# Layer 1's experts in chunks of 1024 tokens and 23 padded tiles, where they had 512 and 15

## The chip, the cores and the metric

The kernel runs on one core of one Trainium2 chip. The core has five engines that run their own instruction streams and wait for one another on semaphores: TensorE (PE, its weight loads listed as PEld), VectorE (DVE), ScalarE (ACT), GpSimd (POOL) and SyncE (SP). DMA queues are fed by SP, POOL and ACT. The metric is device time in microseconds (us) of the whole program; lower is better.

## The reference

Four layers follow one another; each is a recurrence over 512 time steps and then a feed-forward part, added to x (8 sequences of 512 tokens, 256 wide). The change is in the second layer, "layer 1": a gated recurrence whose state at each step is the input of a mixture of 8 experts.

```python
def step(h, xs):                       # 512 steps, state 8 x 256
    z = sigmoid(xzt + h @ U_z + vz)
    r = sigmoid(xrt + h @ U_r + vr)
    hh = tanh(xht + r * h @ U + vh)
    h_new = (1.0 - z) * h + z * hh
...
probs = softmax(xm @ Wg)               # xm: the 4096 states, 8 experts
topk_p, topk_i = top_k(probs, 2)
for e in range(8):                     # on the tokens sent to e
    ye = relu(xs @ W1[e] + b1[e]) @ W2[e] + b2[e]
...                                    # each token: sum of its two, times probs
x = x + out
```

## The kernel before, in words

`layer1` writes all engines' streams out in full. Its time is cut into slots of `SLOT` = 64 steps. The states of a slot make a chunk of 512 tokens (8 sequences x 64 steps); the chunk goes through the experts in the slots after it, while the recurrence goes on. A chunk's 1024 token-expert pairs are sorted by expert into tiles of 128 rows; since each expert's rows are padded to whole tiles, up to 7 tiles are added: `NTILE` = 8 + 7 = 15. There are 8 chunks, so 120 tiles, and every tile is computed, full or not.

For chunk g, step by step:
- Slot g: each 16 steps DVE copies the states into `stage` (L1317).
- Slot g+1, the route: PE multiplies by the gate weights (`score`, L975); DVE subtracts the maximum (L1147, L1148); ACT takes the exponential (L1111); DVE normalizes, finds the two best experts (MAX8, FIND_INDEX8) and writes masks; PE turns the 4 blocks of tokens (`turn`, L989; ACT copies them out, L1099) and ranks the pairs (`rank`); DVE computes where each row goes (`goes`, L1199) and which expert each tile has.
- POOL then sends the rows to DRAM with 8 scatters (`dispatch`, L900), and gathers each tile's weights, 1.2 MB (`weights`, L887), into one of three buffers; the gather for tile m waits until tile m-3 is finished (`y_done`).
- SP loads each tile's rows (`load`, L849) and stores its result (L861). SP is in order: the first two loads of a chunk stand behind the last store of the chunk before.
- From step `FIRST`/2 = 22 of slot g+1 to step 21 of slot g+2 the tiles run on PE: two transposes (`take`, L997), eight matmuls up (L1008), four down (L1018); ACT applies relu (L1092), DVE adds the bias (`finish`, L1218).
- When all are stored, POOL gathers the results back with 8 gathers (`collect`, L914); in its stream they stand behind the next chunk's third weights. DVE waits for all 8 (`got_in`), weighs them by the probabilities (`gate`, L1225, at steps 33 to 36 of slot g+2), PE turns them (`back`, steps 35 to 38) and DVE adds them to x (L1232).

The order is set by a small planner. A step has two halves, and a position `pos` counts halves: after the r and z products (even) and after the third product (odd). `fixed` holds the items with a set position. The others (`stream`) are dealt out evenly by cost over one slot, 0.22 of a step's share to the even half, 0.78 to the odd one. All engines follow that order, and each is in order: an instruction that waits holds up the recurrence's instructions behind it. Two more slots (8 and 9) run without a recurrence: the tail.

One PSUM buffer, `misc`, holds in turn the scores, turned blocks, ranks and taken rows; `misc_free` makes PE wait until the last user's data is read.

Of the kernel before, what the change touches and what calls it, by code (L numbers as in the profile page):

```python
# [694 lines left out]
def layer1(nc, sem, xT, ident, condT, W, U, C, bias, Wg, experts, gathers):  # L695

    STEPS = 16
    COLS = STEPS * B
    SLOT = 64
    CHUNK = SLOT * B  # L700
# [11 lines left out]
    AT_W2, AT_B1, AT_B2, WIDTH = KC * H, KC * H + HC * D, KC * H + HC * D + HC, KC * H + HC * D + HC + D  # L712
    FIRST = 2 * 22
    POS = 2 * SLOT

    fixed = {1: [("score", 0)], 16: [("rank", 0)]}
    for t in range(CT):
        fixed.setdefault(2 * (4 + t) + 1, []).append(("turn", t))  # L720
        fixed.setdefault(2 * (35 + t) + 1, []).append(("back", t))
# [36 lines left out]
    for slot in range(NCH + 2):  # L758
        for pos in range(POS):
            for g, item in items_at(slot, pos):  # L760
                if item[0] in ("score", "rank", "turn", "take", "back"):
                    used_before[g, item] = previous
                    previous = g, item

    with ExitStack() as ctx:
# [27 lines left out]
        stage = [sb(f"stage{j}", [P, KC, CHUNK]) for j in range(2)]  # L793
        scores, prob, row = sb("scores", [P, CT, E]), sb("prob", [P, CT, E]), sb("row", [P, 3, CT])
        top = [sb(f"top{j}", [P, CT, 8]) for j in range(2)]
# [35 lines left out]
        @block.sync  # L831
        def _(sp):
            sp.dma_start(cond_sb[:], chunks(condT)).then_inc(loaded, 16)
            for g in range(NG):
                sp.dma_start(u[:, g], chunks(U[g])).then_inc(loaded, 16)
                sp.dma_start(w[:, g], chunks(W[g])).then_inc(loaded, 16)
                sp.dma_start(c_w[:, g], chunks(C[g])).then_inc(loaded, 16)
                sp.dma_start(bias_row[:, g], bias[g].unsqueeze(0).broadcast_to([3 * THIRD, D])).then_inc(loaded, 16)
            sp.dma_start(wg[:], chunks(Wg)).then_inc(f_loaded, 16)
            sp.wait_ge(zero_ready, 1)  # L840
            for j in range(2):
                sp.dma_start(xe[j].rearrange("(n p) d -> p n d", p=P),
                             zeros[:].unsqueeze(1).broadcast_to([P, NTILE, D])).then_inc(zeroed, 16)
            for g in range(NCH):
                def load(n):
                    m = g * NTILE + n
                    if m >= 2:
                        sp.wait_ge(turned, m - 1)
                    sp.dma_start(rows[m % 2][:], xe[g % 2][n * P:(n + 1) * P, :]).then_inc(rows_in[m % 2], 16)  # L849

                sp.wait_ge(sent, (g + 1) * PAIRS * 16)
                if g >= 2:
                    sp.wait_ge(got_in, (g - 1) * PAIRS * 16)
                load(0)
                load(1)
                for n in range(NTILE):
                    m = g * NTILE + n
                    if n + 2 < NTILE:
                        load(n + 2)
                    sp.wait_ge(y_done, m + 1)  # L860
                    sp.dma_start(ye[g % 2][n * P:(n + 1) * P, :], y[:, m % 2]).then_inc(stored[m % 2], 16)  # L861
# [70 lines left out]
        def _(pe):  # L932
# [36 lines left out]

            def score(g):  # L970
                pe.wait_ge(c_ready, (g + 1) * (SLOT // STEPS))
                misc_free(g, "score", 0)
                for t in range(CT):
                    for k in range(KC):
                        last = nc.tensor.matmul(misc[:, 0, t * E:(t + 1) * E], stage[g % 2][:, k, t * P:(t + 1) * P],  # L975
                                                wg[:, k, :], start=(k == 0), stop=(k == KC - 1))
                last.then_inc(scores_pre, 1)

# [52 lines left out]
            def ffn(slot, pos):  # L1031
                for g, item in items_at(slot, pos):
                    kind = item[0]
                    if kind == "score":
                        score(g)
# [50 lines left out]
        def _(act):  # L1086
# [15 lines left out]
            def ffn(slot, pos):  # L1102
                for g, item in items_at(slot, pos):
                    if item[0] == "up" and item[3] == KC - 1:
                        relu(g, item[1], item[2])
                    if item[0] == "turn":
                        turn(g, item[1])
                if pos == 5 and 0 <= slot - 1 < NCH:
                    g = slot - 1
                    act.wait_ge(exp_in, g + 1)  # L1110
                    nc.scalar.activation(prob[:], scores[:], ACT.Exp).then_inc(expd, 1)  # L1111

# [24 lines left out]
        def _(dve):  # L1137
            links = Chain(dve, dve_d)

            def route(g, pos):  # L1140

                ch, j = links, g % 2
                m = masks.rearrange("p r e -> p (r e)")
                if pos == 3:
                    dve.wait_ge(scores_pre, g + 1)
                    logits = misc[:, 0, 0:CT * E].rearrange("p (t e) -> p t e", e=E)
                    ch.link(nc.vector.tensor_reduce(row[:, 0, :], logits, AX_X, ALU.max))  # L1147
                    nc.vector.tensor_tensor(scores[:], logits, along(row[:, 0, :], E), ALU.subtract).then_inc(exp_in, 1)  # L1148
                if pos == 8:
                    dve.wait_ge(expd, g + 1)  # L1150
                    ch.link(nc.vector.tensor_reduce(row[:, 1, :], prob[:], AX_X, ALU.add))
                    ch.link(nc.vector.reciprocal(row[:, 2, :], row[:, 1, :]))
                if pos == 9:
                    ch.link(nc.vector.tensor_tensor(prob[:], prob[:], along(row[:, 2, :], E), ALU.mult))
# [3 lines left out]
                    ch.link(last)  # L1158
                if pos == 10:
# [4 lines left out]
                if pos == 11:  # L1164
                    ch.link(nc.vector.tensor_copy(idx_f[:], idx[:, :, 0:2]))
# [5 lines left out]
                    dve.wait_ge(masked, g + 1)  # L1171
                if pos == 18:
                    dve.wait_ge(rank_pre, g + 1)
# [3 lines left out]
                                                         ALU.add, ALU.max))  # L1177
                if pos == 19:
# [3 lines left out]
                if pos == 20:  # L1182
                    ch.link(nc.vector.tensor_scalar(tiles[:], tiles[:], 1.0 / P, ROUND, ALU.mult, ALU.add))
                    ch.link(nc.vector.tensor_scalar(tiles[:], tiles[:], -ROUND, None, ALU.add))
                if pos == 21:
                    ch.link(nc.vector.tensor_tensor_scan(ends[:], tiles[:], tiles[:], 0.0, ALU.add, ALU.max))
                    ch.link(nc.vector.tensor_tensor(base[:], ends[:], tiles[:], ALU.subtract))
                if pos == 22:
# [3 lines left out]
                if pos == 23:  # L1192
# [4 lines left out]
                if pos == 24:  # L1197
                    ch.link(nc.vector.tensor_reduce(pos_f[:], pos_e[:], AX_X, ALU.add))
                    nc.vector.tensor_copy(goes[j][:], pos_f[:]).then_inc(placed, 1)  # L1199
                if pos == 25:  # L1200
                    ch.link(nc.vector.tensor_tensor(past[:], along(iota_n[:], E), spread(ends[:], NTILE), ALU.is_ge))
                    ch.link(nc.vector.tensor_reduce(expert[:], past[:], AX_X, ALU.add))
                if pos == 26:
                    ch.link(nc.vector.tensor_scalar(expert[:], expert[:], E - 1.0, float(P), ALU.min, ALU.mult))
# [1241 lines left out]
```

## Time and profile before

| what | us |
|---|---|
| median of 3 runs (lowest, highest) | 5758.49 (5757.42, 5768.69) |
| profiled execution | 5768.0 |
| its span on the core | 5766.2 |
| layer 1: recurrence, 512 steps | 804.1 to 2269.2 |
| layer 1: tail, to the last add to x | 2269.2 to 2414.5 |

Shares of the whole span: PE 82% busy, DVE 43%, ACT 28%, POOL 11%. They are averages over four layers. Layer 1's recurrence is a chain from engine to engine (PE, ACT, DVE, PE, ACT, DVE in each step), so its steps take the chain's time, whatever the busy shares, unless an item in between takes longer than its gap. A column PEclk is TensorE's granted clock as a share of 2.4 GHz: 0.5 is 1.2 GHz.

### The profile page before, as it was taken

The page shows a single profiled execution, that of the slowest core. Times are in us where ns is not written, and L with a number is a line of the kernel's source. Part 1 is how long each engine was busy: PE and PEld are TensorE (multiplying, and loading weights), DVE is VectorE, ACT ScalarE, POOL GpSimd, SP SyncE. Part 2 cuts the span into 40 slices and gives each one's busy share as a digit, 9 for nine tenths or more (in the row PEclk, how much of TensorE's full clock was granted, in tenths as well). Part 3 has the DMA queues.
Part 4 walks back from the last instruction along what each step waited for, and adds up shares of the span by engine and source line. Part 5 has one row for each costly group of instructions (what it writes and reads, how often), then busy time and mean ns, then how long its engine had stood idle before and what let it go on. Part 6 is the DMA issues. An engine that isn't in the chain of part 4 may idle for free. (4 is left out here: it accounts for less than half of the span.)

```text
span 5766.2 us, 207385 instructions
## 1 busy us (share of the span) xinstructions
PE 4756.9 (82%) x84934; PEld 3987.8 (69%) x84934; DVE 2502.0 (43%) x13892; ACT 1594.5 (28%) x9158; POOL 610.7 (11%) x593
## 2 busy tenths in 40 slices
PE   6775668999999999699999349984999999998566
PEld 5774147888888888578888236653898889888233
DVE  1114854454545544134444312224555555555211
ACT  2221222333333333122222001110444444444111
POOL 0000000111111111100000120004000000000144
PEclk9999565899999999779999579995555555555788
DMA  0000010333334334500000122213000000000243
GB/s 35 2 2 17 0 47 3 128 127 135 122 131 138 128 135 150 179 2 2 2 2 2 50 63 72 70 40 106 4 4 4 4 4 4 4 4 4 69 89 75
DMA packets 140978, 311.42 MB, mean 54 GB/s; under 512 B 17508, under 2 KB 109956, under 8 KB 124506
## 3 DMA queue, kind: packets, MB, share of 16 engines
q0 software_dynamic: 41856, 188.63, 10.4%
q1 hardware_dynamic: 93128, 104.96, 5.9%
q8 instruction: 681, 11.16, 0.8%
q10 hardware_dynamic: 5138, 5.25, 0.3%
q14 instruction: 175, 1.43, 0.1%
HBM read 238.61 MB, written 63.71 MB: 52 GB/s over the span
## 5 line engine op out<-in xcount | busy, mean ns | idle before, releaser
L319 PE MATMUL l_ifg<-l_hi,l_wp 128*128 128x8 f16 x12288 | 561.0, 169 | 35.5 <-issue 32.8
L319 PE MATMUL l_ifg<-l_lo,l_wp 128*128 128x8 f16 x12288 | 565.5, 169 | 1.6
L319 PEld LDWEIGHTS l_ifg<-l_hi,l_wp 128*128 128x128 f16 x12288 | 451.8, 105 | 135.4 <-DVE l_hi L408 96.8
L319 PEld LDWEIGHTS l_ifg<-l_lo,l_wp 128*128 128x128 f16 x12288 | 460.2, 105 | 3.1 <-DVE l_lo L413 3.0
L362 ACT ACTIVATE l_s_if<-l_ifg 128x16 f32<-128x16 f32 x1024 | 188.4, 184 | 699.3 <-PE l_ifg L319 637.1
L1008 PE MATMUL l_ps_h<-l_rowsT,l_wbuf 128*128 128x128 f32 x1920 | 347.9, 305 | 20.0 <-issue 15.6
L397 DVE TENSOR_TENSOR l_fc<-l_s_if,l_cell 128x8 f32<-128x8 f32 x1024 | 171.5, 167 | 387.9 <-ACT l_s_if L362 387.9
L298 PE MATMUL l_ifg<-x_T,l_wx 128*128 (+1 forms) x792 | 302.0, 487 | 22.8 <-DVE l_wx L382 22.8
L1018 PE MATMUL l_ps_y<-l_wbuf,l_hid 128*128 128x256 f32 x960 | 297.6, 413 | 0.0
L1008 PEld LDWEIGHTS l_ps_h<-l_rowsT,l_wbuf 128*128 128x128 f32 x1920 | 275.9, 202 | 30.3 <-issue 18.9
L118 PE MATMUL l_pre<-l_hi,l_wp 128*128 128x8 f16 x4096 | 196.1, 171 | 106.1 <-ACT l_hi L211 106.1
L1596 DVE TENSOR_TENSOR l_lo<-l_ring,l_hi 128x16 f16<-128x16 f32 x512 | 111.8, 218 | 382.2 <-ACT l_ring L1540 377.0
L118 PEld LDWEIGHTS l_pre<-l_hi,l_wp 128*128 128x128 f16 x4096 | 165.2, 107 | 144.9 <-ACT l_hi L211 138.6
L1300 DVE TENSOR_TENSOR l_rh_hi<-l_r,l_ring 128x16 f16<-128x16 f32 x512 | 90.0, 176 | 403.3 <-ACT l_r L1123 403.3
L319 PE MATMUL l_o<-l_lo,l_wp 128*128 128x8 f16 x4096 | 263.3, 168 | 0.0
L319 PE MATMUL l_o<-l_hi,l_wp 128*128 128x8 f16 x4096 | 263.3, 168 | 0.0
L234 DVE TENSOR_TENSOR l_lo<-l_ring,l_hi 128x16 f16<-128x16 f32 x512 | 89.8, 175 | 398.0 <-ACT l_ring L212 398.0
L1539 ACT ACTIVATE l_hi<-l_ps_pre 128x16 f16<-128x16 f32 x512 | 94.4, 184 | 537.6 <-PE l_ps_pre L118 537.6
L1092 ACT ACTIVATE l_hid<-l_ps_h,l_wbuf 128x128 f32<-128x128 f32 x480 | 176.4, 368 | 215.2 <-PE l_ps_h L1008 192.2
L887 POOL DMA_INDIRECT l_wbuf<-in_L_ffn_experts_dram,l_w_row x120 | 119.9, 999 | 1078.6 <-DVE l_y L1218 902.6
L319 PEld LDWEIGHTS l_o<-l_lo,l_wp 128*128 128x128 f16 x4096 | 230.7, 104 | 0.0
L319 PEld LDWEIGHTS l_o<-l_hi,l_wp 128*128 128x128 f16 x4096 | 230.7, 104 | 0.0
(399 smaller groups left out, 11350.3 us busy)
## 6 DMA issues: line engine op xcount, KB each, us to landing
l2e_w<-in_L_ffn_W_dram SPq DMA_DIRECT2D x21, 1024.0 KB, 13.6
l_rows<-l_expert_in SPq DMA_DIRECT2D x120, 128.0 KB
l_expert_out<-l_y SPq DMA_DIRECT2D x120, 128.0 KB
l3e_w<-in_L_ffn_w_dram SPq DMA_DIRECT2D x48, 256.0 KB, 3.2
expert_in<-l2r_zeros SPq DMA_DIRECT2D x1, 5124.0 KB
l2e_rows<-expert_in SPq DMA_DIRECT2D x7, 732.0 KB
expert_out<-l2e_y ACTq DMA_DIRECT2D x7, 732.0 KB
x_T<-in_xT_dram SPq DMA_DIRECT2D x1, 4096.0 KB, 13.1
```

The costliest lines, as they stand in the source:

```text
L118: last = nc.tensor.matmul(out, w[:, part, k, cols], state[:, k], start=False, stop=True, skip_group_check=True)
L298: nc.tensor.matmul(out, wx[:, k, cols(g, m)], xT[:, k, bass.ds(base, COLS)], start=first, stop=False, skip_group_check=True)
L319: last = nc.tensor.matmul(sums(p, g, m)[:, at:at + B], wp[:, part, k, cols(g, m)], state[j][:, k], start=False, stop=True, skip_group_chec ...
L362: nc.scalar.activation(s_if[m][:], pre_ifg[p][m][:, I_:F_ + 1, at:at + B], ACT.Sigmoid, scale=back).then_inc(if_done[m], 1)
L397: nc.vector.tensor_tensor(fc[m][:], s_if[m][:, F_], cell[m][:], ALU.mult)
L887: nc.gpsimd.indirect_dma_start(out=wbuf[m % 3][:], out_offset=None, in_=experts, in_offset=bass.IndirectOffsetOnAxis(ap=w_row[g % 2][:, n: ...
L1008: last = nc.tensor.matmul(h_ps[c % 2][:, 0:P], wbuf[m % 3][:, k * H + c * P:k * H + (c + 1) * P], rowsT[:, m % 2, k, :], start=(k == 0), s ...
L1018: last = nc.tensor.matmul(y_ps[:], hid[:, m % 2, c, :], wbuf[m % 3][:, AT_W2 + c * D:AT_W2 + (c + 1) * D], start=(c == 0), stop=(c == HC - 1))
L1092: nc.scalar.activation(hid[:, m % 2, c, :], h_ps[c % 2][:, 0:P], ACT.Relu, bias=wbuf[m % 3][:, AT_B1 + c:AT_B1 + c + 1]).then_inc(hid_read ...
L1300: nc.vector.tensor_tensor(rh_hi, r[:], prev, ALU.mult).then_inc(rh_hi_ready, 1)
L1539: nc.scalar.activation(hi[:], src, ACT.Tanh, scale=back).then_inc(hi_ready, 1)
L1596: nc.vector.tensor_tensor(lo[:], ring[:, p, :, at:at + B], hi[:], ALU.subtract).then_inc(lo_ready, 1)
```

## The change

`SLOT` becomes 128, so a chunk has 1024 tokens, 8 blocks, 2048 pairs and 16 + 7 = 23 tiles; there are 4 chunks and 92 tiles. `FIRST` moves to step 27. The score is split over steps 0 and 1, two turns stand in each of the steps 5 to 8, the rank moves to step 10, and `route`'s DVE positions move by 2 to 4. `gate` and `back` begin at steps 33 and 35 as before, now 8 of each. The exponential is taken as sigmoid(s) / sigmoid(-s): two ACT activations, one DVE reciprocal and one product. SP issues a chunk's first two loads before it stores the last two results of the chunk before. The stage's line numbers move by 3 to 15.

```diff
-    SLOT = 64
+    SLOT = 128
-    FIRST = 2 * 22
+    FIRST = 2 * 27
-    fixed = {1: [("score", 0)], 16: [("rank", 0)]}
+    fixed = {1: [("score", 0)], 3: [("score", 1)], 20: [("rank", 0)]}
     for t in range(CT):
-        fixed.setdefault(2 * (4 + t) + 1, []).append(("turn", t))
+        fixed.setdefault(2 * (5 + t * 4 // CT) + 1, []).append(("turn", t))
         fixed.setdefault(2 * (35 + t) + 1, []).append(("back", t))
...
+            first_loads(0)
             for g in range(NCH):
-                sp.wait_ge(sent, (g + 1) * PAIRS * 16)
                 if g >= 2:
                     sp.wait_ge(got_in, (g - 1) * PAIRS * 16)
-                load(0)
-                load(1)
                 for n in range(NTILE):
                     m = g * NTILE + n
                     if n + 2 < NTILE:
-                        load(n + 2)
+                        load(g, n + 2)
+                    elif n + 2 == NTILE and g + 1 < NCH:
+                        first_loads(g + 1)
...
-                if pos == 5 and 0 <= slot - 1 < NCH:
+                if pos == 7 and 0 <= slot - 1 < NCH:
                     g = slot - 1
                     act.wait_ge(exp_in, g + 1)
-                    nc.scalar.activation(prob[:], scores[:], ACT.Exp).then_inc(expd, 1)
+                    nc.scalar.activation(prob[:], scores[:], ACT.Sigmoid)
+                    nc.scalar.activation(rest[:], scores[:], ACT.Sigmoid, scale=-1.0).then_inc(expd, 1)
...
-                if pos == 8:
+                if pos == 9:
                     dve.wait_ge(expd, g + 1)
+                    ch.link(nc.vector.reciprocal(rest[:], rest[:]))
+                    ch.link(nc.vector.tensor_tensor(prob[:], prob[:], rest[:], ALU.mult))
```

On POOL, from the second chunk's scatters (L900, after: L907) on, the stream before is this; L887 (L894) gathers weights, L914 (L921) results:

```order
33 L900 DMA l_expert_in<-l_send,l_goes 1920x256 x8
34 L887 DMA l_wbuf<-in_L_ffn_experts_dram,l_w_row 128x2308 x3
35 L914 DMA l_got<-l_expert_out,l_goes 128x256 x8
36 L887 DMA l_wbuf<-in_L_ffn_experts_dram,l_w_row 128x2308 x12
37 L900 DMA l_expert_in<-l_send,l_goes 1920x256 x8
```

And after:

```order
33 L907 DMA l_expert_in<-l_send,l_goes 2944x256 x16
34 L894 DMA l_wbuf<-in_L_ffn_experts_dram,l_w_row 128x2308 x3
35 L921 DMA l_got<-l_expert_out,l_goes 128x256 x16
36 L894 DMA l_wbuf<-in_L_ffn_experts_dram,l_w_row 128x2308 x20
37 L907 DMA l_expert_in<-l_send,l_goes 2944x256 x16
```

The order is the same; the scatters and the gathers of results are 16 each in place of 8.

On SP, at the seam between the first chunk (buffers `in0`, `out0`) and the second, before:

```order
70 L849 DMA l1_rows0<-l1_expert_in0 128x256
71 L861 DMA l1_expert_out0<-l1_y 128x256 x3
72 L849 DMA l1_rows1<-l1_expert_in1 128x256
73 L849 DMA l1_rows0<-l1_expert_in1 128x256
74 L849 DMA l1_rows1<-l1_expert_in1 128x256
```

And after:

```order
86 L850 DMA l1_rows0<-l1_expert_in0 128x256
87 L868 DMA l1_expert_out0<-l1_y 128x256
88 L850 DMA l1_rows1<-l1_expert_in1 128x256
89 L850 DMA l1_rows0<-l1_expert_in1 128x256
90 L868 DMA l1_expert_out0<-l1_y 128x256 x2
```

Two loads of the next chunk have moved ahead of the last two stores. On ACT, in the first chunk's route, before:

```order
506 L1132 ACTIVATE l_hh<-l_ps_rh 128x16
507 L1111 ACT_TABLE_LOAD
508 L1111 ACTIVATE l_prob<-l_scores 128x32
509 L1123 ACT_TABLE_LOAD
510 L1123 ACTIVATE l_r<-l_ps_rh 128x16
```

And after:

```order
766 L1142 ACTIVATE l_hh<-l_ps_rh 128x16
767 L1120 ACTIVATE l_prob<-l_scores 128x64
768 L1121 ACTIVATE l_rest<-l_scores 128x64
769 L1133 ACTIVATE l_r<-l_ps_rh 128x16
```

Both table loads are gone, there and in the other chunks' routes.

## Rows read from the trace of the kernel before

**Rows 1.** Windows by slot: us, ACT busy of L1123 (one a step), PEclk, DMA.
```profile
804.10:972.80 168.70, 11.78 (x64) 0.52 0.01 3
972.80:1151.70 178.90, 13.07 (x65) 0.83 0.30 103
...
1525.90:1713.10 187.20, 13.08 (x65) 0.95 0.38 130
...
2084.50:2269.20 184.70, 13.08 (x65) 0.96 0.39 132
2269.20:2414.50 145.30, 0.00 (x0) 0.84 0.59 204
```
**Rows 2.** Windows of one slot's four quarters, L1123 alone.
```profile
1525.90:1577.30 51.40, 4.23 (x17) 0.90 0.30 102
1577.30:1625.50 48.20, 2.95 (x16) 0.93 0.46 152
1625.50:1670.10 44.60, 2.95 (x16) 1.00 0.38 130
1670.10:1713.10 43.00, 2.95 (x16) 1.00 0.41 137
```
**Rows 3.** Timeline, ACT, route of that slot: start, us, instruction.
```profile
1537.68 1.28 ACT L1111 ACT_TABLE_LOAD   x1
1538.98 0.23 ACT L1111 ACTIVATE l_prob<-l_scores 128x32 f32<-128x32 f32 x1
1539.22 1.28 ACT L1123 ACT_TABLE_LOAD   x1
1540.52 0.18 ACT L1123 ACTIVATE l_r<-l_ps_rh 128x16 f32<-128x16 f32 x1
```
**Rows 4.** Windows of two scores (L975): PE and PEld busy, PEclk, DMA.
```profile
972.80:980.00 7.20, 3.56 (x16) 3.49 (x16) 0.50 0.00 0
1525.90:1531.00 5.10, 1.93 (x16) 1.86 (x16) 0.95 0.01 3
```
**Rows 5.** Timeline, PE, first tile of a chunk; idle before it and what ended it.
```profile
1409.92 0.44 PE L997 MATMUL l_ps_misc<-ident,l_rows 128*128 128x128 f32 x2 [1.59 <-DMA l_rows<-l_expert_in]
```
**Rows 6.** Timeline, ACT, two turned blocks one behind the other.
```profile
2278.16 0.38 ACT L1099 ACTIVATE l_send<-l_ps_misc 128x256 f32<-128x256 f32 x1 [0.53 <-PE l_ps_misc L989]
2279.07 0.38 ACT L1099 ACTIVATE l_send<-l_ps_misc 128x256 f32<-128x256 f32 x1 [0.53 <-PE l_ps_misc L989]
```
**Rows 7.** Timeline, POOL, a collect beside the recurrence: first and last gather.
```profile
1409.67 1.00 POOL L914 DMA_INDIRECT l_got<-l_expert_out,l_goes  x1 [0.69 <-issue]
...
1418.79 1.00 POOL L914 DMA_INDIRECT l_got<-l_expert_out,l_goes  x1 [0.30 <-issue]
```
**Rows 8.** Timeline, DVE, the same chunk: its last result, its first gate.
```profile
1406.70 0.42 DVE L1218 TENSOR_TENSOR l_y<-l_ps_y,l_wbuf 128x256 f32<-128x256 f32 x1
...
1441.15 0.35 DVE L1225 TENSOR_SCALAR l_got<-l_got,l_top 128x256 f32<-128x256 f32 x1
```
**Rows 9.** Timeline, POOL, tail: scatters, weights, gathers; first and last of each eight.
```profile
2287.95 1.03 POOL L900 DMA_INDIRECT l_expert_in<-l_send,l_goes  x1 [0.30 <-issue]
...
2296.99 0.97 POOL L900 DMA_INDIRECT l_expert_in<-l_send,l_goes  x1 [0.30 <-issue]
...
2302.30 0.98 POOL L887 DMA_INDIRECT l_wbuf<-in_L_ffn_experts_dram,l_w_row  x1 [1.67 <-issue]
...
2396.01 1.00 POOL L914 DMA_INDIRECT l_got<-l_expert_out,l_goes  x1 [14.93 <-DMA l_expert_out<-l_y]
...
2405.13 0.99 POOL L914 DMA_INDIRECT l_got<-l_expert_out,l_goes  x1 [0.30 <-issue]
```
**Rows 10.** Timeline, DVE, tail: results, gates, adds to x.
```profile
2320.72 0.42 DVE L1218 TENSOR_TENSOR l_y<-l_ps_y,l_wbuf 128x256 f32<-128x256 f32 x1 [4.93 <-PE l_ps_y L1018]
...
2338.28 0.42 DVE L1218 TENSOR_TENSOR l_y<-l_ps_y,l_wbuf 128x256 f32<-128x256 f32 x1 [1.77 <-PE l_ps_y L1018]
...
2390.42 0.42 DVE L1218 TENSOR_TENSOR l_y<-l_ps_y,l_wbuf 128x256 f32<-128x256 f32 x1 [3.57 <-PE l_ps_y L1018]
2393.04 0.42 DVE L1218 TENSOR_TENSOR l_y<-l_ps_y,l_wbuf 128x256 f32<-128x256 f32 x1 [2.20 <-PE l_ps_y L1018]
2407.91 0.35 DVE L1225 TENSOR_SCALAR l_got<-l_got,l_top 128x256 f32<-128x256 f32 x1 [14.45 <-DMA l_got<-l_expert_out,l_goes]
...
2414.07 0.42 DVE L1232 TENSOR_TENSOR x_T<-l_ps_misc,x_T 128x256 f32<-128x256 f32 x1 [0.84 <-PE l_ps_misc L1028]
```

More of the change, by code:

```diff
@@ L761, in layer1 @@
                 if item[0] in ("score", "rank", "turn", "take", "back"):
+                    assert item != ("score", 1) or previous == (g, ("score", 0))
                     used_before[g, item] = previous
@@ L793, in layer1 @@
         stage = [sb(f"stage{j}", [P, KC, CHUNK]) for j in range(2)]
-        scores, prob, row = sb("scores", [P, CT, E]), sb("prob", [P, CT, E]), sb("row", [P, 3, CT])
+        scores, prob, rest = (sb(n, [P, CT, E]) for n in ("scores", "prob", "rest"))
+        row = sb("row", [P, 3, CT])
         top = [sb(f"top{j}", [P, CT, 8]) for j in range(2)]
@@ L843, in _, with load, first_loads @@
                              zeros[:].unsqueeze(1).broadcast_to([P, NTILE, D])).then_inc(zeroed, 16)
-            for g in range(NCH):
[L845 to L849, printed above, removed]
-                sp.wait_ge(sent, (g + 1) * PAIRS * 16)
+            def load(g, n):
+                m = g * NTILE + n
+                if m >= 2:
+                    sp.wait_ge(turned, m - 1)
+                sp.dma_start(rows[m % 2][:], xe[g % 2][n * P:(n + 1) * P, :]).then_inc(rows_in[m % 2], 16)
+            def first_loads(g):
+                sp.wait_ge(sent, (g + 1) * PAIRS * 16)
+                load(g, 0)
+                load(g, 1)
+            first_loads(0)
+            for g in range(NCH):
                 if g >= 2:
                     sp.wait_ge(got_in, (g - 1) * PAIRS * 16)
-                load(0)
-                load(1)
                 for n in range(NTILE):
@@ L968, in misc_free, with score @@
                     pe.wait_ge(x_ready, b * CT + n[0] + 1)
[L970 to L973, printed above, removed]
+            def score(g, half):
+                if half == 0:
+                    pe.wait_ge(c_ready, (g + 1) * (SLOT // STEPS))
+                    misc_free(g, "score", 0)
+                for t in range(half * CT // 2, (half + 1) * CT // 2):
                     for k in range(KC):
@@ L976, in score @@
                                                 wg[:, k, :], start=(k == 0), stop=(k == KC - 1))
-                last.then_inc(scores_pre, 1)
+                if half == 1:
+                    last.then_inc(scores_pre, 1)
             def rank(g):
@@ L1034, in ffn @@
                     if kind == "score":
-                        score(g)
+                        score(g, item[1])
                     if kind == "rank":
@@ L1143, in route @@
                 m = masks.rearrange("p r e -> p (r e)")
-                if pos == 3:
+                if pos == 5:
                     dve.wait_ge(scores_pre, g + 1)
@@ L1148, in route @@
                     nc.vector.tensor_tensor(scores[:], logits, along(row[:, 0, :], E), ALU.subtract).then_inc(exp_in, 1)
-                if pos == 8:
+                if pos == 9:
                     dve.wait_ge(expd, g + 1)
+                    ch.link(nc.vector.reciprocal(rest[:], rest[:]))
+                    ch.link(nc.vector.tensor_tensor(prob[:], prob[:], rest[:], ALU.mult))
+                if pos == 10:
                     ch.link(nc.vector.tensor_reduce(row[:, 1, :], prob[:], AX_X, ALU.add))
                     ch.link(nc.vector.reciprocal(row[:, 2, :], row[:, 1, :]))
-                if pos == 9:
+                if pos == 11:
                     ch.link(nc.vector.tensor_tensor(prob[:], prob[:], along(row[:, 2, :], E), ALU.mult))
@@ L1158, in route @@
                     ch.link(last)
-                if pos == 10:
+                if pos == 12:
                     carry(dve, passed_d)
@@ L1163, in route @@
                     ch.link(last)
-                if pos == 11:
+                if pos == 13:
                     ch.link(nc.vector.tensor_copy(idx_f[:], idx[:, :, 0:2]))
@@ L1171, in route @@
                     dve.wait_ge(masked, g + 1)
-                if pos == 18:
+                if pos == 22:
                     dve.wait_ge(rank_pre, g + 1)
@@ L1177, in route @@
                                                          ALU.add, ALU.max))
-                if pos == 19:
+                if pos == 23:
                     ch.link(nc.vector.tensor_tensor(before[:], run[:], tot[:], ALU.subtract))
@@ L1181, in route @@
                                                            before[:, :, 0], ALU.add, ALU.subtract))
-                if pos == 20:
+                if pos == 24:
                     ch.link(nc.vector.tensor_scalar(tiles[:], tiles[:], 1.0 / P, ROUND, ALU.mult, ALU.add))
                     ch.link(nc.vector.tensor_scalar(tiles[:], tiles[:], -ROUND, None, ALU.add))
-                if pos == 21:
+                if pos == 25:
                     ch.link(nc.vector.tensor_tensor_scan(ends[:], tiles[:], tiles[:], 0.0, ALU.add, ALU.max))
                     ch.link(nc.vector.tensor_tensor(base[:], ends[:], tiles[:], ALU.subtract))
-                if pos == 22:
+                if pos == 26:
                     ch.link(nc.vector.scalar_tensor_tensor(base[:], base[:], float(P), before[:, :, 0],
@@ L1191, in route @@
                     ch.link(nc.vector.tensor_tensor(off[:], before[:], along(base[:], PAIRS), ALU.add))
-                if pos == 23:
+                if pos == 27:
                     nc.vector.tensor_tensor(pos_e[:], misc[:, 0, 0:PAIRS * E].rearrange("p (r e) -> p r e", e=E),
@@ L1196, in route @@
                     ch.link(nc.vector.tensor_tensor(pos_e[:], pos_e[:], masks[:], ALU.mult))
-                if pos == 24:
+                if pos == 28:
                     ch.link(nc.vector.tensor_reduce(pos_f[:], pos_e[:], AX_X, ALU.add))
                     nc.vector.tensor_copy(goes[j][:], pos_f[:]).then_inc(placed, 1)
-                if pos == 25:
+                if pos == 29:
                     ch.link(nc.vector.tensor_tensor(past[:], along(iota_n[:], E), spread(ends[:], NTILE), ALU.is_ge))
                     ch.link(nc.vector.tensor_reduce(expert[:], past[:], AX_X, ALU.add))
-                if pos == 26:
+                if pos == 30:
                     ch.link(nc.vector.tensor_scalar(expert[:], expert[:], E - 1.0, float(P), ALU.min, ALU.mult))
```

## The prediction

> **What bounds the kernel now.** I read the windows by slot first, then one slot by quarters, then the timelines of the places where a slot costs more than its steps.
>
> Slot 0 runs the recurrence without experts: 168.70 us for 64 steps, so 2.636 us a step [rows 1]. TensorE is 52% busy there: the chain from engine to engine sets the pace. 512 such steps would take 1349.6 us; the recurrence took 1465.1 (804.1 to 2269.2). The other 115.5 us are what the experts cost beside it: 10.2 in slot 1 (a route, but few tiles), and about 18 in each later slot: 18.5 in slot 4, 16.0 in slot 7, whose last steps no longer prepare later inputs [rows 1].
>
> Where in a slot? A quarter without experts is 42.2 us. The quarters of slot 4 are over by 9.2, 6.0, 2.4 and 0.8 [rows 2]. The first holds the route; the second the seam, where SP cannot load the next chunk's first rows until the last results are stored, and the first `take` ends 1.59 us of idle TensorE on that DMA [rows 5]. The last two hold ten or so tiles and cost 3.2 together. So tiles fit almost free into the recurrence's gaps. What costs is what comes once a chunk.
>
> After the last step nothing hides anything: the tail takes 145.3 us [rows 1].
>
> **The change in the recurrence.** Seven routes beside the recurrence become three, in slots 1 to 3 of 128 steps. Fewer tiles (92 for 120) are worth little, since tiles were nearly free.
>
> Slot 1: it cost 10.2. Its score took 3.56 us at half clock [rows 4]; two halves of twice the work in all do about the same again in the next step, and turns come in pairs, 0.91 us apart in the tail [rows 6], which lie partly in the steps' gaps. The two table loads, 1.28 us each with ACT's next instruction right behind them [rows 3], go (2.6). I take 10.5, bounds 8 to 18.
>
> Slots 2 and 3, the route: 9.2 before, 6.6 without table loads, twice 9.2 = 18.4 if everything doubled. The score is 1.93 us at .95 [rows 4] and is split into two such pieces, of which the second falls on a step of its own; reductions, masks and searches on DVE widen, but move into more positions. I take 8, near the lower end, because fixed costs of the instructions and waits stay one a chunk.
>
> The Trainium skill ("ScalarE: Activation LUTs", What ACT_TABLE_LOAD costs) says a switch of table sets is a load of about 1283 ns and a drain of about 1380 ns. The load agrees with [rows 3], but `r` starts at 1540.52, directly at the load's end, so no drain is seen. With the page's drain, an estimate, a route would lose 5.3 rather than 2.6 and the total below would be some 8 us lower.
>
> The seam: SP's first loads stand ahead of the last two stores, so I take its cost at 0. The bound is the second quarter against the fourth, 48.20 - 43.00 = 5.2 [rows 2]. The two stores behind the loads are late if the scatters aren't done, but these start after step 14 (37 us into the slot), take 16 x 1.29 = 20.7 us [rows 9] and so end, at 58, well before step 27 (71). Tile stretch and gates over a longer slot: +1 (0 to 3).
>
> A new wait: the gates. The tiles end at step 26 in place of 21, but the gates still begin at step 33, and there are 16 gathers in place of 8. Before, the last result started at 1406.70, the first gate at 1441.15 [rows 8], 34.45 us later, of which some 5.2 were the seam; 29.25 for the order's distance. Five steps less (13.2) leaves 16.1. The gathers started 2.97 us after that result, 1.30 apart ((1418.79 - 1409.67)/7) [rows 7, 8]; they landed 1.8 us after the last one ended (2405.13 + 0.99 to 2407.91) [rows 9, 10]. For 16: 2.97 + 15 x 1.30 + 1.00 + 1.8 = 25.3 us. DVE waits for all of them, and behind the waiting gate in DVE's stream stand the steps' own products, so the recurrence stops for 25.3 - 16.1, about 9 us (8 to 10), and TensorE, idle meanwhile, comes back at a lower clock as in slot 0 (.52 [rows 1]); 1 more for that. Before, 8 gathers were in after 14.9 and the wait was hidden. It comes twice: chunk 0 in slot 2, chunk 1 in slot 3. Chunks 2 and 3 fall in the tail.
>
> Sum: 10.5 + 2 x (8 + 0 + 1 + 10) - 2.5 (last steps, 187.20 - 184.70 [rows 1]) = 46. So the recurrence takes 1395.6, 69.5 less.
>
> **The change in the tail.** Let S be its start. Before, the scatters began at S+18.75 and ended at S+28.8, and the first result came at S+51.5 [rows 9, 10]. Now the larger route is about 2.5 later (S+21.3), 16 scatters at 1.29 end at S+41.7, and the three weight gathers take 4 more. Then POOL gathers chunk 2's results, 15 x 1.30 + 1.00 + 1.8, in at S+68. This collect stood behind the first result before, since its gates did; with the tiles starting later, at step 27, the first gate now stands ahead of the first result on DVE. So the first result comes at S+69, +17.5. From it to the fourth took 17.6 (2338.28 - 2320.72), and takes about 22 with four gates and adds more: S+91. Then a tile each 5.21 ((2390.42 - 2338.28)/10): the twenty-second at S+184.8, the last 2.6 later at S+187.4, where it was S+123.8. Of these 63.6, 41.7 are eight more tiles that run at the tail's pace. Behind them 8 more gathers (10.4), and 4 more gates and adds: all four took 6.2 to the last add's start [rows 10], I take 5. Together +79 (75 to 85).
>
> **Sum.** +79 - 69.5 = +9.5 us. The profiled execution took 5768.0, 9.5 above the runs' median of 5758.5 and near their highest; the difference applied to the median gives 5768. A measurement of this kernel can tell about 0.2% from no change, 11.5 us: 5747 to 5770 is "the same". The forecast lies inside it, near its upper edge. Its own range: the bounds on route (-1.4 to +10 for each of two), stall and tail make 5752 to 5784 plausible.
>
> **Rivals.**
>
> *The gathers stay hidden* (faster). If the gathers start sooner or the steps between stretch to 25 us, no gate waits. For it: the stall rests on a difference of two numbers. Against it: 16 issues at 1.30 on one in-order engine are 20.5 us alone, more than the 16.1 available. Without the stall the recurrence is 20 shorter, and if the tail's first gate waits less too, by a few more: about 5745.
>
> *The route's work is not absorbed* (slower). Scores, turns and searches double within fixed positions, and where a piece is longer than a step's gap, DVE's or PE's order holds up the next step. Then a route costs 18.4, +10 in each of three slots: 5798. For it: the first quarter's 9.2 is the largest excess of a slot [rows 2]. Against it: 2.6 of that is table loads, and the pieces lie in more positions. It decides from a second half-score that costs over 3 us.
>
> *TensorE's clock falls during the tiles* (slower). Tiles are spread thinner: 23 over 128 steps, 0.18 a step, where it was 0.23. The granted clock was .52 in slot 0 with none, and 1.00 in the last quarters [rows 1, 2]. If the thinner filling gives 1.2 GHz, each of some 60 tiles beside the recurrence could cost 1.5 us, as the score's 3.56 for 1.93 [rows 4] shows what work costs there: +90, 5858. Against it: slot 1, with tiles in only its last two thirds, has .83 already [rows 1]. The Trainium skill ("TensorE: Matmul & The Clock Gate", What's actually happening) calls the throttled clock the default, which activity releases; by that rule thinner work is the risk, and [rows 1] agree as far as slot 0 goes.
>
> *The change does not do what it says*: the order shows the table loads gone and the loads moved, so I give this nothing.
>
> **How the numbers follow.** Forecast .65, hidden gathers .17, route not absorbed .13, clock .05. The predicted time is the forecast's, 5768. The range 5744 to 5794 takes in the first rival's time and most of the second's, leaves out the clock and tails, about .2. Faster by over 11.5 us: most of the first rival, and a little of the forecast's lower tail, .17. Slower: two rivals (.18) and some two fifths of the forecast, since its centre is only 2 below the edge: .44. The same: .39.
>
> **What the profile after would show.** The recurrence at about 1396 us and the tail at about 224. No table loads in ACT's rows of layer 1's stage. No idle TensorE on the first `take` for a load of rows at step 27. In slots 2 and 3, DVE idle about 9 us, ended by the gathers' DMA, ahead of the first gate; if that idle is under 2 us, the first rival holds. The route's first 16 steps some 8 us above 42.2; 18 would be the second rival. A granted clock near 1.00 in the tiles' steps, or the third. In the tail, 5.2 us a tile and a first result about 69 us in; if the first result comes before the gates, the tail is some 17 us shorter and I am wrong there.

## The result and the profile after

The changed kernel took 5788.16 us (median of 5 runs, 5780.06 to 5793.89) against 5759.07 before: a ratio of 1.0042, 95% interval 1.0026 to 1.0058. Run again beside the experiments it gave 1.0041 (1.0026 to 1.0055). It is slower, by some 24 us by that ratio and by 29 by the medians: inside the range of 5744 to 5794, and beyond both the 5770 up to which the prediction counts "the same" and, by its median, the forecast's own 5752 to 5784.

Three stretches changed, and they nearly cancel. All are from the two profiled executions:

| stretch | before | forecast | after | second profile of after |
|---|---|---|---|---|
| layer 1's recurrence | 1465.1 | 1395.6 | 1407.8 | 1400.4 |
| layer 1's tail | 145.3 | 224 | 246.1 | 240.9 |
| layers 2 and 3 (unchanged) | 3351.7 | as before | 3335.3 | 3329.9 |

The windows by slot, the last one the tail (us; ACT busy of L1133, once a step; granted clock; DMA), answer to [rows 1]:

```profile
800.80:1138.30 337.50, 23.74 (x129) 0.51 0.01 3
1138.30:1493.00 354.70, 23.58 (x128) 0.85 0.27 93
1493.00:1851.80 358.80, 23.59 (x128) 0.94 0.32 107
1851.80:2208.60 356.80, 23.40 (x127) 0.95 0.32 108
2208.60:2454.70 246.10, 0.00 (x0) 0.79 0.51 174
```

Slot 0 shows 2.637 us a step (2.636 before), and the clock in slots 2 and 3 is as before. The first 64 steps of slot 2, in four windows of 16, answer to [rows 2]:

```profile
1493.00:1543.30 50.30, 2.95 (x16) 0.84 0.20 64
1543.30:1587.50 44.20, 2.95 (x16) 0.95 0.50 171
1587.50:1637.20 49.70, 2.95 (x16) 0.93 0.24 79
1637.20:1679.50 42.30, 2.95 (x16) 0.97 0.31 107
```

The route costs 8.1 over 42.2, the seam has fallen from 6.0 to 2.0, and the third window is new: 7.5 over, where it was 2.4. That is the gates' wait, on DVE's timeline in slots 2 and 3 (start, length, and in brackets the idle time before with what ended it), against [rows 8]:

```profile
1597.03 0.35 DVE L1240 TENSOR_SCALAR l_got<-l_got,l_top 128x256 f32<-128x256 f32 x1 [6.80 <-DMA l_got<-l_expert_out,l_goes]
...
1958.96 0.35 DVE L1240 TENSOR_SCALAR l_got<-l_got,l_top 128x256 f32<-128x256 f32 x1 [9.30 <-DMA l_got<-l_expert_out,l_goes]
```

ACT's route has no table loads any more (against [rows 3]); the second sigmoid overlaps the first:

```profile
1505.97 0.25 ACT L1120 ACTIVATE l_prob<-l_scores 128x64 f32<-128x64 f32 x1
1506.11 0.25 ACT L1121 ACTIVATE l_rest<-l_scores 128x64 f32<-128x64 f32 x1
1507.59 0.18 ACT L1133 ACTIVATE l_r<-l_ps_rh 128x16 f32<-128x16 f32 x1 [1.23 <-PE l_ps_rh L118]
```

In the tail a tile takes 5.2 to 5.5 us on average (5.2 before), but the first result is late (DVE; first two results, last result, first gate and last add of chunk 3; against [rows 10]):

```profile
2294.24 0.42 DVE L1233 TENSOR_TENSOR l_y<-l_ps_y,l_wbuf 128x256 f32<-128x256 f32 x1
2305.31 0.42 DVE L1233 TENSOR_TENSOR l_y<-l_ps_y,l_wbuf 128x256 f32<-128x256 f32 x1
...
2417.61 0.42 DVE L1233 TENSOR_TENSOR l_y<-l_ps_y,l_wbuf 128x256 f32<-128x256 f32 x1 [2.19 <-PE l_ps_y L1027]
2443.05 0.35 DVE L1240 TENSOR_SCALAR l_got<-l_got,l_top 128x256 f32<-128x256 f32 x1 [25.01 <-DMA l_got<-l_expert_out,l_goes]
...
2454.27 0.42 DVE L1247 TENSOR_TENSOR x_T<-l_ps_misc,x_T 128x256 f32<-128x256 f32 x1 [0.84 <-PE l_ps_misc L1037]
```

With S = 2208.6 the first result starts at S+85.6, not S+69, and the last at S+209.0, not S+187.4. Behind the last come 16 gathers, 25.0 us, and eight gates and adds, 11.2, both as worked out. POOL and SP show why the first is late (POOL: last scatter, third weight gather, first gather of results; SP's issues: a chunk's first two loads, then the last two stores of the chunk before; against [rows 9]):

```profile
2255.93 0.97 POOL L907 DMA_INDIRECT l_expert_in<-l_send,l_goes  x1 [0.30 <-issue]
...
2259.87 0.99 POOL L894 DMA_INDIRECT l_wbuf<-in_L_ffn_experts_dram,l_w_row  x1 [0.30 <-issue]
2271.11 1.00 POOL L921 DMA_INDIRECT l_got<-l_expert_out,l_goes  x1 [10.25 <-DMA l_expert_out<-l_y]
```

```profile
2258.35 0.80 SPq L850 DMA_DIRECT2D l_rows<-l_expert_in  x2
2259.19 1.23 SPq L868 DMA_DIRECT2D l_expert_out<-l_y  x2
```

The two results were ready at S+36.5 and S+40.4. Their stores are behind loads that wait for all 16 scatters; so they go out at S+50.6, at once with three weight gathers, and land so late that POOL stands idle for 10.25 us ahead of the gathers.

### The profile page after: what moved, and what is told of

The parts are those of the page before. It is cut to its first block and busy times, and to the rows that moved or that the text cites. A ratio compares the mean times of both kernels' runs of the same rounds, so it can differ in the third digit from the quotient of the medians.

```text
span 5790.0 us, 205273 instructions
## 1 busy us (share of the span) xinstructions
PE 4722.3 (82%) x84182; PEld 3930.7 (68%) x84190; DVE 2473.0 (43%) x13744; ACT 1535.4 (27%) x9031; POOL 581.3 (10%) x565
## 5 line engine op out<-in xcount | busy, mean ns | idle before, releaser
L298 PE MATMUL l_ifg<-x_T,l_wx 128*128 (+1 forms) x792 | 303.0, 488 | 21.3 <-DVE l_wx L382 21.3
L1017 PE MATMUL l_ps_h<-l_rowsT,l_wbuf 128*128 128x128 f32 x1472 | 266.3, 303 | 33.3 <-issue 29.8
L118 PEld LDWEIGHTS l_pre<-l_hi,l_wp 128*128 128x128 f16 x4096 | 165.2, 107 | 144.9 <-ACT l_hi L211 138.6
L118 PEld LDWEIGHTS l_ps_rh<-l_hi,l_up 128*128 128x128 f16 x4096 | 155.9, 100 | 133.8 <-DVE l_hi L1326 116.8
L1017 PEld LDWEIGHTS l_ps_h<-l_rowsT,l_wbuf 128*128 128x128 f32 x1472 | 211.2, 202 | 44.0 <-issue 36.5
L118 PE MATMUL l_ps_rh<-l_hi,l_up 128*128 128x32 f16 (+3 forms) x4096 | 190.7, 180 | 58.5 <-DVE l_hi L1326 48.0
L1133 ACT ACTIVATE l_r<-l_ps_rh 128x16 f32<-128x16 f32 x512 | 94.3, 184 | 540.7 <-PE l_ps_rh L118 539.5
L1027 PE MATMUL l_ps_y<-l_wbuf,l_hid 128*128 128x256 f32 x736 | 237.4, 424 | 0.0
L371 ACT ACTIVATE l_tc<-l_cell 128x8 f32<-128x8 f32 x1024 | 213.6, 209 | 71.1 <-DVE l_cell L402 22.2
```

Source lines behind the costliest of these rows:

```text
L118: last = nc.tensor.matmul(out, w[:, part, k, cols], state[:, k], start=False, stop=True, skip_group_check=True)
L298: nc.tensor.matmul(out, wx[:, k, cols(g, m)], xT[:, k, bass.ds(base, COLS)], start=first, stop=False, skip_group_check=True)
L371: nc.scalar.activation(tc[m][:], cell[m][:], ACT.Tanh).then_inc(tc_done[m], 1)
L1017: last = nc.tensor.matmul(h_ps[c % 2][:, 0:P], wbuf[m % 3][:, k * H + c * P:k * H + (c + 1) * P], rowsT[:, m % 2, k, :], start=(k == 0), s ...
L1027: last = nc.tensor.matmul(y_ps[:], hid[:, m % 2, c, :], wbuf[m % 3][:, AT_W2 + c * D:AT_W2 + (c + 1) * D], start=(c == 0), stop=(c == HC - 1))
L1133: nc.scalar.activation(r[:], sums(0, p)[:, :, at:at + B], ACT.Sigmoid, scale=forth).then_inc(r_done, 1)
```

## The experiments

Times are of the stage in each profile, and ratios of runs on the same chip, against the kernel before.

**The changed kernel again** (no edit).

> The changed kernel once more, beside the others. If the layer's own time repeats, the recurrence is again near 1407.8 us and the tail near 246.1; what varies between executions is then outside layer 1 (layer 3 took some 11 us less in the profiled execution after than in the one before). If layer 1 itself varies by 10 us or more, the stage times of single profiles can't be compared to a few us.

Recurrence 1400.4, tail 240.9, layers 2 and 3 at 3329.9. Layer 1's parts repeat to 5 to 7 us here. The recurrence of the kernel before spreads further, from 1458.0 to 1471.0 in four profiles of the same work (three of them come with the empty instructions below), so a difference of less than some 13 us between two single profiles means little. The gain in layers 2 and 3 repeats (16 and 22 us).

**The two other edits without the size** ("the companion's edits" in the text below): `SLOT` 64, sigmoids, loads ahead of the stores. In short:

```diff
 SLOT = 64                        # and NTILE 15, FIRST 22, positions as before
-nc.scalar.activation(prob, scores, Exp)
+... Sigmoid(s), Sigmoid(-s), reciprocal, product
+first_loads(g + 1) ahead of the last two stores
```

> Chunks of 512 tokens as before, with both of the companion's edits: the exponential by sigmoids and SP's first loads ahead of the last two stores. Theory (each chunk costs a route and a seam, and both edits take something off each): 7 routes lose 2.6 us of table loads, 18 together, and 6 seams lose up to 5.2, 31 together, so the recurrence falls from 1465 to about 1416; the tail gets longer by 5 to 10, as the last stores stand behind the scatters there: about 40 us faster than before, some 65 faster than the changed kernel. Rival (the size of the chunk gave the recurrence its 57 us): the recurrence stays above 1450 and the whole within 15 us of before.

Ratio 0.9943 (0.9928 to 0.9958), 5727.73 us: 33 to 36 faster than before, by ratio and by medians. Recurrence 1421.6, tail 147.5, layers 2 and 3 at 3354.2. So the edits beside the size are worth 43 us of recurrence. The size, with the positions that came with it, is worth 14 to 21 us of recurrence on top of them and costs 93 to 99 of tail. (All profiles below with the same code in the recurrence, four at 1024 and two at 512, make that 12 to 25.)

**One edit at a time**, at `SLOT` 64.

> The kernel before with one edit: the exponential by two sigmoids, a reciprocal and a product, so no table loads beside the recurrence; chunks and SP's order as before. Theory by the rows (a switch costs its load alone, 1.28 us, twice a route): 7 routes lose 2.6 each, recurrence 18 us shorter (1447), only in each slot's first quarter; the second quarter stays at about 6 over. Theory by the page's rule (1.28 of load and 1.38 of drain): 5.3 a route, recurrence 37 shorter (1428). Rival (DVE's two added instructions eat what ACT gains): less than 8.

Ratio 0.9973 (0.9962 to 0.9983). Recurrence 1444.2, 21 shorter than before. Its seven first quarters are 23.9 us shorter in sum than those of the kernel before, and 19.9 to 22.5 shorter than in three more profiles of that kernel's work: 2.8 to 3.4 a route, near the loads alone (2.6). The Trainium skill ("ScalarE: Activation LUTs", What ACT_TABLE_LOAD costs) has a drain beside each load, by estimate 5.3 a route; the measured gain does not agree with it. One second quarter was long (10.3 over), which ate some of it.

The tail was not expected to change and took 137.7, 8 less. SP's order is still that of the kernel before there, but the chunk's last result came 2 us sooner: its store went out at S+30.3, just ahead of the three weight gathers, and POOL's gathers of results followed these at once, at S+34.4. In the kernel before, the last store went out at S+32.3, among the weight gathers, POOL idled 6.50 us for it, and the gathers began at S+40.6. (S is the tail's start in each.) POOL's first gather of results, in the kernel before and with the sigmoids:

```profile
2309.79 1.00 POOL L914 DMA_INDIRECT l_got<-l_expert_out,l_goes  x1 [6.50 <-DMA l_expert_out<-l_y]
```

```profile
2283.06 1.01 POOL L915 DMA_INDIRECT l_got<-l_expert_out,l_goes  x1 [0.30 <-issue]
```

Layers 2 and 3 took 3362.1, 10 more, which nothing here explains.

> The kernel before with SP's first loads ahead of the last two stores, the exponential as before. Theory (each seam waits for rows that stand behind stores): the second quarters of slots 2 to 7 fall from about 5.5 over to 2.3, the first quarters stay at about 9; recurrence 15 to 20 us shorter than before, the tail up to 7 longer. Rival (the rows are late because their load shares the queues with three weight gathers, whatever its place): second quarters above 4.

Ratio 0.9976 (0.9965 to 0.9987). Recurrence 1443.8; second quarters of slots 2 to 7 at 1.8 to 3.1 over, where they were 4.0 to 6.1; first quarters 3 shorter in sum; tail 150.8, 5 longer. The two edits lie in different quarters, and their sum, 42, is nearly the 43 that both gave.

**Gates later**, in the changed kernel. The edit, in short:

```diff
-fixed ... 2 * (35 + t) + 1 ... ("back", t);  gate at pos // 2 - 33
+fixed ... 2 * (45 + t) + 1 ... ("back", t);  gate at pos // 2 - 43
```

> The changed kernel with gate and back ten steps later (from steps 43 and 45). Theory (DVE's waits of 6.8 and 9.3 us before the first gate stop the recurrence, and in the tail the first result stands behind the gates): no such wait in slots 2 and 3, recurrence shorter by 16 to 18; in the tail the first result comes before the gathers, and the last results 5 to 15 earlier: 20 to 32 us faster than the changed kernel. Rival (the wait only takes slack that would be lost elsewhere, such as to the tiles' weights behind the gathers on POOL): the recurrence is shorter by less than 6.

5766.17 us, ratio 1.0005 (0.9995 to 1.0015): 0.3 to 0.4% below the changed kernel, 16 to 21 us where 20 to 32 were expected. Recurrence 1383.3, 17 to 24 shorter, no idle of DVE ahead of the gates in slots 2 and 3; the third window is 1.0 over. In the tail the first result comes at S+61.8, over 20 us earlier, yet the tail is 241.9: the third result is at S+92.8. TensorE's order has the fourth tile's first product ahead of the third tile's last, and the fourth tile's weights stand on POOL behind the 16 gathers, so TensorE idles ahead of that product:

```profile
2274.64 2.05 PE L1017 MATMUL l_ps_h<-l_rowsT,l_wbuf 128*128 128x128 f32 x8 [21.59 <-issue]
```

The rival, with its weights behind the gathers, holds there, and the theory in the recurrence.

**Stores first, at the last chunk alone.** The edit, in short:

```diff
-elif n + 2 == NTILE and g + 1 < NCH:
+elif n + 2 == NTILE and g + 2 < NCH:
     first_loads(g + 1)
+# and first_loads(NCH - 1) behind the last store of the chunk before
```

> The changed kernel, but in front of the last chunk SP stores the two last results of the chunk before first and then loads the new chunk's rows, as in the kernel before. Theory (in the tail the two stores wait behind loads that wait for all 16 scatters, and then share the DMA queues with three weight gathers, so that POOL idles 10.25 us before the gathers of results): that idle falls under 2 us, the first result comes some 10 us earlier, and the tail is 8 to 11 shorter at the same recurrence. Rival (the stores are slow because of the traffic, or the first tile's rows are late instead): tail shorter by less than 3.

Ratio 1.0023 (1.0015 to 1.0032). POOL's gathers of results now follow the weights with 0.30 idle, 13 us earlier in time and 10.0 earlier against the same scatters:

```profile
2256.74 0.99 POOL L896 DMA_INDIRECT l_wbuf<-in_L_ffn_experts_dram,l_w_row  x1 [0.30 <-issue]
2258.03 1.01 POOL L923 DMA_INDIRECT l_got<-l_expert_out,l_goes  x1 [0.30 <-issue]
```

Tail 231.1, recurrence 1403.8. The first result comes at S+72.2 (S+82.2 in the changed kernel's second profile).

**Both moves.**

> The changed kernel with the gates ten steps later and, at the last chunk only, the stores ahead of the loads. Theory (the two losses are in different places and add up): recurrence about 1383, tail about 231, the whole some 30 us below the changed kernel and 5 to 15 below before. Rival (with the gates later, the gathers in the tail are no longer what the tiles wait for, so the stores are worth nothing): tail at 240 and the whole no better than with the later gates alone.

5757.25 us, ratio 0.9991 (0.9980 to 1.0002). Recurrence 1383.4, tail 232.1: they add up. With its two waits gone the chunk of 1024 is level with before, and still some 30 us behind the 512 with both edits. Level is only the total: layers 2 and 3 give it 15 us. Layer 1 alone takes 1615.5 us, where the kernel before took 1610.4 and the 512 with both edits 1569.1.

**A shorter tail:** the last 8 of the last chunk's tiles left out.

> The changed kernel without the last 8 of the last chunk's 23 tiles (their rows are not computed; the gathers, gates and adds are all there). Theory (in the tail a tile costs TensorE's pace, 5.2 us, and nothing else runs): tail 42 us shorter (199 to 204), recurrence the same. Rival (the tail's length is set by the gathers, DMA traffic or the route and not by the number of tiles): less than 25.

Tail 199.2, 41.7 less than the second profile's 240.9; recurrence 1396.9. Both have their first result at S+82.2, so the price of a tile in the tail is 5.2. Its total (5767.38) fell by less, because layers 2 and 3 were back at 3357.8.

That price is not TensorE's pace alone, as the expectation has it. Where no tile waits, results follow one another in 3.7 us. In the changed kernel's tail TensorE idles 15 times, 26.8 us in all, ahead of a tile's first product, and in the kernel before 6 times, 10.0 us. The profile lists this as "issue", but the product waits for its tile's weights: in the four of the 15 where the trace has the landing of a gather of weights, the idle ends 0.09 us behind it. Here a gather of weights, which landed at 2336.50, and the product that waited:

```profile
2330.27 0.99 POOL L894 DMA_INDIRECT l_wbuf<-in_L_ffn_experts_dram,l_w_row  x1 [8.23 <-DVE l_y L1233]
```

```profile
2336.59 1.13 PE L1017 MATMUL l_ps_h<-l_rowsT,l_wbuf 128*128 128x128 f32 x8 [1.83 <-issue]
```

So part of a tile's 5.2 us in the tail is a wait for its 1.2 MB of weights: with three buffers their gather goes out only when the tile three before is finished. No run tried a fourth buffer.

**Why layers 2 and 3 changed.** Their code is the same. Layer 3's recurrence is a loop of 32 steps, run 16 times. TensorE's timeline at one end of it, before and after:

```profile
4747.44 0.48 PE L319 MATMUL l_ifg<-l_hi,l_wp 128*128 128x8 f16 x12 [2.03 <-issue]
```

```profile
4779.71 0.49 PE L319 MATMUL l_ifg<-l_hi,l_wp 128*128 128x8 f16 x12 [0.86 <-DVE l_hi L408]
```

Before, TensorE waits for nothing that the profile shows; after, for DVE, less long. DVE in turn had idled there on "issue", at the end of its own loop:

```profile
4778.70 0.17 DVE L397 TENSOR_TENSOR l_fc<-l_s_if,l_cell 128x8 f32<-128x8 f32 x1 [1.40 <-issue]
```

The longest distance of two sigmoids at this seam is 4.1 to 4.5 us before, and 3.0 to 3.3, one step later, in every run of the changed kernel with all its tiles; between other steps it is mostly 2.09. The instruction queue's rows of the page (packets, MB), before, after and with 8 tiles left out:

```profile
q8 instruction: 681, 11.16, 0.8%
```

```profile
q8 instruction: 659, 10.80, 0.8%
```

```profile
q8 instruction: 673, 11.03, 0.8%
```

With less code than the changed kernel, the last one fetched 14 packets more, and its seam was back at 4.1 to 4.7 us. Against the kernel before it has 1912 records of matmuls and weight loads less and 8 packets less, 239 a packet; the changed kernel has 1496 less, 6 packets at that rate, and lost 22. The 16 left over are as many as layer 3's loop has runs. (The page's other instruction row, q14, is at 175 before and at 186 to 187 with the changed kernel, 8 tiles left out or not, so it does not follow the seam.) Empty instructions ahead of layer 1 were to move the code:

> The kernel before with 448 empty TensorE instructions put in ahead of layer 1's first matmul, so that the code behind them lies at other addresses; the work is unchanged. Theory (the 16 to 22 us that layers 2 and 3 gained with chunks of 1024, at unchanged code, come from where TensorE's code lies): the seam of layer 3's loop, 4.3 to 4.5 us every 32 steps before and 3.1 after, changes, and layer 3's recurrence gets shorter by up to 16 us, or longer. Rival (the gain comes from something else, such as the other engines' code or the memory layout): seam at 4.3 to 4.5 and layers 2 and 3 within 3 us of 3352.

> The same with 128 empty instructions in place of 448. Theory (place of TensorE's code): another seam than with 448, somewhere between 3 and 5 us. Rival: 4.3 to 4.5 us as before, layers 2 and 3 within 3 us of 3352.

> The kernel before with 32 empty TensorE instructions ahead of layer 1's first matmul; 128 and 448 had left layer 3's seam at 4.3. Theory (the place of TensorE's code decides, but by a unit smaller than those two numbers share): seam of layer 3's loop other than 4.3 to 4.5 us, towards 3.1. Rival (not TensorE's code alone): 4.3 to 4.5 us and layers 2 and 3 within 3 us of 3352.

Nothing changed in any of the three (seam 4.3 to 4.5 in the median, layers 2 and 3 at 3351.9 to 3352.6), but neither did the 681 packets, even with 448 more: the empty instructions seem not to have been loaded at all, so these runs decide nothing. Their recurrences, 1458.0 to 1471.0, and tails, 144.2 to 144.9, show how far the kernel before repeats. The last run moved the code with real matmuls, in the 512-token kernel with both edits:

```diff
+for _ in range(12):
+    nc.tensor.matmul(vps[0][0:3 * THIRD, 0:B], cond3[:, 0, :], c_w[:, 0, 0, 0:B], start=True, stop=True)
```

> Chunks of 512 with both of the companion's edits, and 12 small extra matmuls (8 columns, overwritten at once) ahead of layer 1's first product, so that TensorE's code behind them lies 48 instructions further on (12 matmuls are 24 matmul and 24 weight-load records). The changed kernel has 744 of each fewer, 1488; counted in the instruction queue's packets (681 before, 659 after, 673 with 8 tiles less in the tail) code shrinks by a packet for about 250 instructions and the loop of layer 3, run 16 times, by one more each time in the changed kernel alone. 48 further on is the same place within a packet as 1488 back. Theory (the place of TensorE's code): 665 packets or so, the seam of layer 3's loop at 3.1 us in place of 4.5, layers 2 and 3 some 20 us shorter (near 3333), and layer 1 as with both edits (recurrence 1422, tail 148): about 5710, 50 below before. Rival (something else in the changed kernel): 681 packets, seam 4.5, layers 2 and 3 near 3354 and the whole at 5728 to 5735.

5776.01 us, ratio 1.0021 (1.0012 to 1.0031): 45 to 48 us slower than without the 12 matmuls. Layer 1 is as expected (1419.8 and 147.3), layers 2 and 3 took 3407.4, 53 more, and the packets rose to 686. In layer 2, a loop of 64 steps, whose ends had cost no more than the same step inside the loop (2.62), six ends now cost 5.3 to 5.8, as here:

```profile
2554.68 0.37 PE L118 MATMUL l_ps_pre<-l_hi,l_wp 128*128 128x8 f16 x8 [2.96 <-issue]
```

Behind each of these ends the granted clock of eight steps is .52 to .77, so 1.2 GHz for most of that time, where twenty steps on it is 1.00, 2.4 GHz. Eight steps behind the fourth of them (PE, PEld, DVE, ACT, POOL, granted clock, DMA):

```profile
2839.30:2855.50 16.20, 15.93 (x159) 12.62 (x160) 6.56 (x32) 2.64 (x19) 0.00 (x0) 0.53 0.00 1
```

Of the 45 us that layer 2's recurrence lost, the ends themselves are 17, and 28 are the steps behind them.

The edit is nothing but TensorE code ahead, so that its amount moves unchanged loops by tens of us is shown. That it acts by where the loops' code comes to lie is the reading that fits the packets; no run shows the place itself. That 48 further on is the same place as 1488 back was wrong, and which place is good stays open. That the changed kernel's own 16 to 22 us come from there is supported by the packets and by the run with fewer tiles, which has the same buffers; it is not shown by a run that moves nothing else, and the 10 us more that layers 2 and 3 took with the sigmoids alone came without any change of TensorE's code.

## Why the prediction was right, and where not

One reading was wrong: "TensorE is 52% busy" in slot 0 takes the granted clock in [rows 1] for a busy share. TensorE's records are busy 87% of that slot (the same window, with PE, PEld, DVE, ACT and POOL):

```profile
804.10:972.80 168.70, 146.45 (x3196) 122.27 (x3193) 76.47 (x516) 40.11 (x256) 0.00 (x0) 0.52 0.01 3
```

That the chain sets the pace holds by another figure: slot 4's last quarter, at a clock of 1.00 and with tiles in it, took 43.00 us [rows 2], slot 0's quarters at .52 took 42.2, so twice the clock did not shorten the steps.

- **What bounds the kernel.** Right: routes and seams cost, tiles hardly do. Removing a part of each, with all tiles kept, gave 43 us.
- **Table loads.** 2.8 to 3.4 us a route measured, 2.6 taken.
- **Seam.** Taken as 0 in place of 5.2; 1.0 to 2.0 over in the second windows of slots 2 and 3, so about 4 gained.
- **Route.** 11.6 in slot 1 and 8.1 to 9.5 later, where 10.5 and 8 were taken; the rival with 18 fell. But the sign that was to decide for this rival came: every second half-score, and some of the first, is 3.56 us of matmuls at half clock and stops its step for 3.1 us (steps of 5.7 us), where both halves had been priced at 1.93. The sign was set too low; the sum of the 16 steps decides against the rival.
- **The new wait.** Right in place and about in size: 6.8 and 9.3 us idle where 8 to 10 were the bounds, 17 to 24 in all when removed, against 20.
- **Sum of the recurrence.** -57 and -65 in two profiles, -69.5 forecast. Slot 1 cost 17, 6 to 7 more than taken; some 5 of that in the first profile are single steps of 3.4 to 4.0 us in the slot's later half, which the bounds of the tile stretch left out.
- **Tail.** Wrong in size: +101 and +96, where +79 was worked out and 85 was the bound. The step that failed reads "Then POOL gathers chunk 2's results ... in at S+68": it takes the gathers to follow the third weights. They start 10 us later, since SP's new order puts the stores behind the scatters; with the stores first they followed at once, and the tail was 10 to 15 shorter. I had priced that order for the recurrence alone, where the scatters end long before. Beside it the scatters started at S+28.1 and S+24.6, not S+21.3: the score, 2.19 us before, took 6.64 in the first profile, at a granted clock of .56 in its window, and 3.88 in the second, at .78. The eight more tiles (41.7 for 41.7), the gathers and the adds were right; the whole way from the first result to the last took 123.4 and 121.7 where 118.4 was worked out, a stretch in which tiles wait for their weights.
- **Layers 2 and 3.** Left out, -16 and -22. Without it the changed kernel would have taken 5804 us or more, 40 above before and outside the stated range. That the measured time lies in the range is this luck.
- **Rivals.** Hidden gathers: no. Clock: .94 and .95 in slots 2 and 3, no; it fell to half for a while at the half-scores.

## What to carry to other kernels

A larger chunk pays its fixed costs less often, but the last chunk has nothing to hide behind: here each tile moved into the tail cost 5.2 us, part of it a wait for the tile's weights, and the recurrence gave back 14 to 21 us in all, 38 with the gates moved. When an in-order queue is reordered, price each chunk's place apart, the last one first: a store behind, or among, three large gathers held POOL for 6.5 to 11.9 us here, at either size. The edits that lower the cost of each chunk won some 35 us without touching its size; try these before the size.

## What was not expected of the hardware

The same loops, in code that nobody touched, took 53 us more with 12 more matmuls ahead of them: the idle at a loop's end is listed as "issue" (2.96 us in the row above), the steps behind it run at a lower granted clock, which cost more than the idle itself, and the packets of the instruction queue rose. In the changed kernel they took 16 to 22 less, with fewer packets; the cause there is argued and not shown. A change of a few tenths of a per cent in a long program has to be read stage by stage, since the total alone can hide or feign it.
